# Filling the q and k stacks of an attention stage from SBUF instead of through a DRAM scratch, with the MLP weights loaded one unit later

### Which function is being tuned?

```python
x = x + spectral(layernorm(x), W_q, W_kv, W_o)     # FFT per head, cumulative sum, product
h = layernorm(x)                                   # the FFN's hidden_states, 1024 x 256
u = rmsnorm(h, ln1_w)
q, k, v = (u @ Wq.T, u @ Wk.T, u @ Wv.T)           # 16 heads of 16
scores = where(causal, q @ k.T / sqrt(16), lowest)
attn = softmax(scores) @ v @ Wo.T
mod = 0.1 * tanh(attn @ A)
g = rmsnorm(h, ln2_w)
gate = silu(g @ W_in.T + mod * (g @ A) @ B)
x = x + h + gate * (g @ W_up.T) @ W_down.T
```

### What was edited?

A slot of a stack is copied straight from the part in SBUF: 64 partitions of 512 columns of a part become 16 partitions by 4 heads of the stack. The eight writes to `spread` and their semaphores are gone. SyncE no longer goes through all eight projections before the first unit; `load_stacks` waits for the parts that it reads. The loads of b and of the three MLP weights stand behind the stack copies of unit 2 (`un == NG - 2`) instead of unit 1, and wait until the stacks of groups 1 to 3 have landed, since the copies read region_c, where the weights go.

```diff
-        spread = nc.dram_tensor("spread", (2, 3, NC, NG, HD, G * BANK), BF16, kind="Internal").ap()
...
             def load_stacks(g, c, landed):
+                hf, rows_of_g = g // (NG // NI), slice(g % (NG // NI) * G * HD, (g % (NG // NI) + 1) * G * HD)
                 for w, stack in enumerate((q_stack, k_stack)):
+                    n = PROJECTIONS.index((hf, c, w)) + 1
+                    sp.wait_ge(part1, n)
+                    sp.wait_ge(part2, n)
+                    sp.wait_ge(part3, n)
                     for slot, part0 in enumerate((Q_PART, K_PART)[w]):
-                        sp.dma_start(stack[slot * HD:(slot + 1) * HD, g, c, :, :].rearrange("p h n -> p (h n)"),
-                                     spread[w, part0, c, g]).then_inc(landed, 16)
-
-            for n, (hf, c, w) in enumerate(PROJECTIONS):
-                sp.wait_ge(part1, n + 1)
-                sp.wait_ge(part2, n + 1)
-                sp.wait_ge(part3, n + 1)
-                sp.dma_start(
-                    spread.rearrange("w k c g d (h n) -> w c (g d h) k n", h=G)[w, c, hf * P:(hf + 1) * P, :, :],
-                    part[w][hf][:, :, c * BANK:(c + 1) * BANK]).then_inc(parts_out[hf], 16)
-                if n == 1:
-                    sp.wait_ge(parts_out[0], 16 * 2)
-                    load_stacks(0, 0, first_stacked)
-                if n == 2 * NC - 1:
-                    sp.wait_ge(parts_out[0], 16 * 2 * NC)
-                    load_stacks(0, 1, stacked[0])
+                        sp.dma_start(stack[slot * HD:(slot + 1) * HD, g, c, :, :],
+                                     part[w][hf][rows_of_g, part0, c * BANK:(c + 1) * BANK]).then_inc(landed, 16)
+
+            load_stacks(0, 0, first_stacked)
+            load_stacks(0, 1, stacked[0])
 
             for un in range(NU):
                 g, c = divmod(un, NC)
...
                 if un < NG - 1:
-                    sp.wait_ge(parts_out[(un + 1) * NI // NG], 16 * 2 * NC)
                     for half in range(NC):
                         load_stacks(un + 1, half, stacked[un + 1])
-                if un == 1:
-
+                if un == NG - 2:
+
+                    for g in range(1, NG):
+                        sp.wait_ge(stacked[g], 16 * STACK_LOADS * NC)
                     sp.wait_ge(base_ready, NT)
                     sp.wait_ge(pe_ut, NT)
                     sp.dma_start(b_sb, b).then_inc(ld_b, 16)
```

More of the change, by code:

```diff
@@ L389, in seq_preln_kernel @@
             sem(f"ld_{n}") for n in ("wo", "mask", "cst", "spec", "attn", "ln", "mlp", "b", "b_stacked"))
-        parts_out = [sem(f"parts_out{n}") for n in range(NI)]
         first_stacked, stacked = sem("first_stacked"), [sem(f"stacked{n}") for n in range(NG)]
```

### What did one profiled run look like?

The page is one execution under the profiler, slowest core; times in us unless marked ns, Lnnn a source line. Parts: engine busy times, 40 slices in busy tenths (PEclk is TensorE's granted clock), DMA queues, the critical chain, the costliest instruction groups (busy, mean ns, idle before and its releaser), DMA issues.

```text
span 316.0 us, 4846 instructions
## 1 busy us (share of the span) xinstructions
PE 274.0 (87%) x1610; PEld 157.6 (50%) x1610; DVE 212.3 (67%) x672; ACT 131.9 (42%) x233; POOL 92.2 (29%) x57
## 2 busy tenths in 40 slices
PE   1589987779598969998999259999999999999996
PEld 1445554434364413344334033344247677778996
DVE  0837899887378997999999979893056643445211
ACT  1144533133125405646754326746873443344000
POOL 9951445377300000346996930000000000000000
PEclk9969999999778976999999859999999999999999
DMA  7800000003565405796010000000000000000111
GB/s 218 266 0 0 1 2 1 0 0 125 176 192 172 122 18 136 221 318 141 1 28 2 0 2 3 2 2 3 2 0 3 0 0 2 0 0 0 35 50 52
DMA packets 13041, 18.14 MB, mean 57 GB/s; under 512 B 2568, under 2 KB 10600, under 8 KB 13016
## 3 DMA queue, kind: packets, MB, share of 16 engines
q1 hardware_dynamic: 13016, 17.82, 19.3%
HBM read 13.33 MB, written 4.19 MB: 55 GB/s over the span
## 4 chain that ended last, share of the span: by engine, by line
PE 61%; DVE 21%; issue 7%; ACT 4%; DMA 4%; SPq 2%; POOL 0%; DVEq 0%; ACTq 0%; POOLq 0%
PE pair L754 11%; PE bank L670 10%; PE pv L701 10%; PE pair L684 9%; PE bank L800 7%; PE pair L546 3%; DVE junk L1160 3%; PE pair L690 2%; DVE mparts L1174 2%; DMA region_b<-in_x 2%; PE pv L754 2%; PE pair L645 1%; SPq L449 1%; DVE veps L1039 1%; DVE mpart L1171 1%
## 5 line engine op out<-in xcount | busy, mean ns | idle before, releaser
L1160 DVE CUSTOM_DVE_ANT_0 junk<-bank,cst 128x512 bf16<-128x512 f32 (+1 forms) x192 | 96.0, 552 | 16.4 <-PE bank L670 15.7
L935 ACT ACTIVATE region_a<-pair 128x1024 f32<-128x1024 f32 (+3 forms) x96 | 74.5, 811 | 62.1 <-PE pair L690 42.4
L670 PE MATMUL bank<-k_stack,q_stack 96*128 96x512 bf16 (+1 forms) x192 | 55.6, 358 | 6.1 <-DMA k_stack<-spread 3.6
L684 PE MATMUL pair<-q_stack,k_stack 99*128 99x512 bf16 (+3 forms) x192 | 52.7, 344 | 0.4 <-ACT region_a L935 0.4
L701 PE MATMUL pv<-region_a,vals 128*32 128x512 f32 (+3 forms) x384 | 41.1, 501 | 0.1
L670 PEld LDWEIGHTS bank<-k_stack,q_stack 96*128 96x128 bf16 x192 | 17.5, 103 | 45.5 <-DVE mpart L1160 31.1
L684 PEld LDWEIGHTS pair<-q_stack,k_stack 99*128 99x128 bf16 x192 | 18.5, 102 | 16.4 <-ACT region_a L935 5.0
L690 PE MATMUL pair<-later_b,ident_b 128*128 128x128 bf16 x128 | 26.2, 226 | 0.0
L800 PE MATMUL bank<-w_down_hi,hidden 128*128 128x256 f32 x128 | 23.3, 284 | 0.0
L800 PEld LDWEIGHTS bank<-w_down_hi,hidden 128*128 128x128 f32 x128 | 20.0, 192 | 0.0
L957 ACT ACTIVATE vals<-pair 128x512 f32<-128x512 f32 x16 | 9.6, 598 | 24.9 <-PE pair L764 24.8
(11 more groups left out here) (140 smaller groups left out, 478.2 us busy)
## 6 DMA issues: line engine op xcount, KB each, us to landing
spread<-region_c SPq DMA_DIRECT2D x8, 384.0 KB, 3.3
q_stack<-spread SPq DMA_DIRECT2D x48, 64.0 KB, 2.2
k_stack<-spread SPq DMA_DIRECT2D x48, 64.0 KB, 2.2
region_b<-in_x SPq DMA_DIRECT2D x2, 512.0 KB, 6.8
region_c<-in_win_t SPq DMA_DIRECT2D x1, 1024.0 KB, 5.5
region_c<-in_wup_t SPq DMA_DIRECT2D x1, 1024.0 KB, 9.3
region_c<-in_wdown_t SPq DMA_DIRECT2D x1, 1024.0 KB, 14.3
out<-region_b SPq DMA_DIRECT2D x8, 128.0 KB, 1.7
```

Source lines behind the costliest of these rows:

```text
L670: nc.tensor.matmul(bank[use % RING][:, 0:keys], q_stack[0:KROWS, g, i // QT, j, i % QT * P:(i % QT + 1) * P], k_stack[0:KROWS, g, k, j, 0: ...
L684: last = nc.tensor.matmul(pair[m % 2][:, e, 0:BANK - q0], k_stack[0:KROWS + MROWS, g, b // QT, j, b % QT * P:(b % QT + 1) * P], q_stack[0: ...
L935: nc.scalar.activation(probs[:, m % PRING, :, 0:columns], pair[m % 2][:, :, 0:columns], ACT.Exp, scale=HD ** -0.5).then_inc(exp_ready, 1)
L1160: nc.vector.tensor_tensor_reduce(junk[:, use % RING, 0:keys], bank[use % RING][:, 0:keys], cst[:, mask:mask + keys], 1.0, LOWEST, ALU.add, ...
```

### How fast was the old version?

| | us |
|---|---|
| time, median of 2 runs | 318.87 (318.32 to 319.43) |
| the profiled execution's own time | 317.81 |
| its span | 316.0 |
| TensorE busy (matmul) | 274.0 (87%) |
| VectorE busy | 212.3 (67%) |
| ScalarE busy | 131.9 (42%) |
| GpSimd busy | 92.2 (29%) |

### Faster or slower?

The edit cost 4.3% of the run time.

The changed kernel takes 331.77 us (median of 11 runs, 329.92 to 335.37), the kernel before 319.56 us in the same comparison. The ratio is 1.043, with a 95% interval of 1.0385 to 1.0482; it compares the mean of the fast executions alone, 331.8 us against 318.0, since four of the ten executions of the kernel before lie in a slower state, as some do in the experiments. The profiled execution has a span of 330.2 us against 316.0.

A forecast was written before the change was run, and what follows sets the result against it. VectorE's maxima and TensorE run almost gapless, late only by buffers that in-order SyncE fills. 318.9 - 3.5 (start) + 2.5 (group 1) + 9.6 (unit 3's rows) - 1.5 (hidden) + 1 (clock) = 327 us, 80% range 315 to 337.

The forecast's parts named there:

- The start: At the first score matmul: copies land at 81.6, start gains 2.5 us, perhaps 1 more because TensorE idles less.
- the clock's term: At the attention's start: perhaps 1 us more gained because TensorE idles less.
- The copies' issue: On SyncE: each SBUF-to-SBUF copy takes 0.68 us with the gap, a group of 24 takes 16.3 us instead of 11.
- Group 1's stacks: In the attention: group 1 lands 5 us later, half of it waited for, 2.5 us lost.
- Unit 3's maxima rows: Before unit 3's first score pair: issued behind the weights at 154, landed at 160, wanted about 150.4; TensorE waits 9.6 us.
- the forecast net gain of 1 us: Before unit 3's first score pair: the rows are wanted at about 150.4 instead of 151.43.
- What was hidden, and the clock behind the wait: At unit 3's wait: three score banks hide 1.5 us of it; a lower clock afterwards costs 1 us.
- The later weights themselves: At the MLP: issuing its weights later costs nothing, since the MLP starts 85 us on.
- The sum: Whole kernel: 318.9 us becomes 327; slower by over 2% had chance 0.55, within 2% 0.37, faster 0.08.
- The way to the other side: On SyncE: copies issue in 0.45 us, unit 3's rows are hardly late, time 315.5 us; no separate chance given.

### Why the direction and most of the mechanism were right, and several terms were off

The main cause of the 4.3% is one wait of 14.2 us. SyncE issues every DMA in program order. Unit 3's twelve maxima rows, 12 KB without which TensorE can't make the unit's first score pair, were ready at 142.6 us, but stood behind group 3's 24 stack copies (SBUF to SBUF) and four loads, of b and the MLP weights, were issued at 151.2 and landed at 160.8, right behind the 3 MB of weights. With the weights alone moved behind the rows, the kernel took 1.0061 of the time before in place of 1.043 and the wait was 0.2 us; with group 3's copies moved behind them too, and the weights one unit later again, it took 0.990 and had no such wait.

Point by point:

- **The start.** Forecast: the first scores 2.5 us earlier and 1 us more from the clock. Measured: 84.18 to 81.72, 2.46 us, but 5.3 us at unit 0's maxima rows, with TensorE at a granted clock of 1.00 in the 84 to 95 us stretch in place of 0.72. The mechanism was right, the clock's term was 2.8 and not 1. That it is the clock, and not the way by which the stacks come, shows in the time from the first scores to unit 0's rows: 12.5 us at 0.72 before, 9.7 us at 1.00 after, and 11.4 us at 0.90 in the run with the weights moved, whose copies are those of the kernel after.
- **The copies' issue.** Forecast from the SBUF-to-SBUF copies that existed: 0.68 us each with the gap. Measured: 0.594 us at the median against 0.42 for a load from DRAM, and with some longer ones among them 16.5, 15.8 and 16.5 us for the three groups of 24, where the forecast had 16.3. Right.
- **Group 1's stacks.** Forecast: 2.5 us lost. Measured: a wait of 4.75 us, after which unit 1's rows came 3.9 us ahead of before in place of 5.3, so 1.4 us lost. All three kernels with every group copied directly have this wait (4.75, 4.2 and 4.2 us); with the scratch put back and only the weights late it is 0.22.
- **Unit 3's maxima rows.** This is the term that was off by most. Forecast: issued at 154, landed at 160, wanted at 150.4, a wait of 9.6 us, of which the three score banks hide 1.5. Measured: issued at 151.2, landed at 160.8, wanted at 146.7, a wait of 14.2 us. The landing was off by under 1 us, by two errors that cancel: the rows went out 3 us earlier and took 9.6 us in place of 6. Of the 4.6 us that the wait was longer, 3.7 are in the moment at which TensorE wanted the rows, since the stage was 4.8 us ahead there and not the forecast net gain of 1 us. A gain ahead of an obstacle that does not move with it is not a gain: the faster the stage came there, the longer it stood.
- **What was hidden, and the clock behind the wait.** Forecast: the three score banks that VectorE can still work on hide 1.5 us, and 1 us is lost to the clock. Measured: VectorE stood for 14.2 us as well, so nothing was hidden, and from unit 3's rows to unit 4's the shift is 17.2 us, 3 more than the wait. The granted clock was 0.62 between 161 and 169 us, where the kernel before had 1.00 in that stretch and in 147 to 161; that the 3 us are the clock's fits this, and no run separates it.
- **The later weights themselves.** Forecast: they cost nothing. Measured, with the stacks filled through DRAM as before and the weights alone late: a ratio of 1.0043 (0.9994 to 1.0092), which is not held apart from zero.
- **The sum.** Forecast +8 us, measured +13.8 by the times (331.8 against 318.0 us) and +14.2 in the profiled span. By the moments at which VectorE copies out each unit's maxima rows, -5.0 at unit 3, +17.2 there, and +2.0 between unit 4's and unit 7's rows make the 14.2. The 327 us lay low by 5 in a range of 315 to 337.
- **The way to the other side.** It was that copies issue in 0.45 us, that unit 3's rows are then hardly late and the time is 315.5 us. The copies issued in 0.594 us. The run with the scratch kept, whose loads do issue in that time, and the weights late, still waited 4.5 us there: a short issue spares one half of the wait, not the half in the queue.

The Trainium skill, page "DMA: Bandwidth & Descriptors", section "Issuing engines are not separate DMA queues", calls the time on the sequencer to initiate a DMA "usually small relative to the DMA itself". For one copy the trace agrees (0.594 us of issue, 2.6 to landing), but 24 of them in a row, group 3's, hold the issuer for 16.5 us (130.84 to 147.36), and that is what the rows behind them waited for. The same page, section "Queues, rings and completion order", says that each DMA engine takes the descriptors of a ring in order; that agrees with rows that landed 0.4 us after the weight load issued ahead of them, where without it they took 2.2 us.

Not settled: why the run with the weights alone moved had a lower clock than the kernel after in its units up to unit 3. It did in the one execution that was profiled, the slowest of its ten (323.0 us against a median of 320.57). Its 0.6% above the kernel before did not all come there: at unit 3's rows that execution was still 0.6 us ahead of the kernel before, and at unit 4's 2.6 us behind, after a wait of 3.28 us for VectorE's small operations, as the last section shows them.

### What carries over to other kernels?

Where one engine issues all DMAs in order, read its timeline as a critical resource: the number of issues times the time of each, and for each small transfer that compute waits on, what stands ahead of it in program order and what is still draining in the queue. Put bulk that nobody needs soon behind the next urgent transfer, not in front of it; here a move of two blocks in SyncE's program turned 1.043 into 0.990 with the same copies. Copying directly in place of going through DRAM can save bytes (here 47% of the HBM reads and three quarters of the writes) and still lose, if the bytes were not the limit and each direct copy holds the issuer longer (here 0.594 us against 0.420).

### What was not expected of the hardware?

Four small VectorE operations on 128x16 values, 0.175 us each at the median, took up to 4.47 us when GpSimd was splitting the MLP's activations and weights. VectorE's and GpSimd's timelines of the kernel after (start, length):

```profile
186.78 4.50 POOL L1007 TENSOR_TENSOR u_lo<-u_t,u_hi 128x2048 fp32r<-128x2048 f32 x1
186.85 4.47 DVE L1160 CAST mparts<-mpart 128x16 bf16<-128x16 f32 x1
191.23 1.90 POOL L1006 CAST w_down_hi<-region_c 128x2048 fp32r<-128x2048 f32 x1
191.35 1.80 DVE L1161 TENSOR_TENSOR mrest<-mpart,mparts 128x16 f32<-128x16 f32 x1
193.19 0.17 DVE L1162 CAST mparts<-mrest 128x16 bf16<-128x16 f32 x1
193.20 4.51 POOL L1007 TENSOR_TENSOR w_down_lo<-region_c,w_down_hi 128x2048 fp32r<-128x2048 f32 x1
193.40 4.35 DVE L1163 TENSOR_TENSOR mparts<-mrest,mparts 128x16 bf16<-128x16 f32 x1
```

In these rows each slow operation begins just behind one of GpSimd's and ends with it. The one that began 0.01 us ahead, at 193.19, took 0.17. The Trainium skill, page "SBUF — State Buffer", section "Who interferes with whom", describes a port pair that the two engines share and that the first to issue holds for its whole instruction; the trace agrees. The kernel before has such operations too, and their sum over all units is 16.4 us before and 17.5 after, and all of TensorE's waits for them 12.8 us before and 11.5 after, so this is not what made the 14.2 us. But they make the longest wait of TensorE in the kernel before, 9.49 us ahead of unit 5's maxima rows:

```profile
184.93 0.59 PE L658 MATMUL bank<-ident_b,mparts 128*12 128x128 bf16 x4 [9.49 <-DVE mparts L1175]
```

The time at which the weights land decides which maxima are hit: with the weights behind unit 4's rows the long wait was 10.26 us, ahead of unit 7's rows. No run here tries to take this wait away.
